# Gate rounds placed in the attention block's tail, and w2 read as f32 by the expert tiles

### What does this kernel compute?

```
x: [2, 8192, 1024] f32
x = x + attention(layernorm(x), qk, ov)            # causal, one head of width 1024
x = x + ffn(layernorm(x))

attention: scores = xn @ qk @ xn.T / 32, causal softmax, @ xn @ ov
ffn:   scores  = softmax(xt @ gate_w.T)                    # 16 experts
       keep 2 of 4 groups by their maximum, then top 4 experts
       y = sum over the 4 of  score * (silu(xt @ w1[e]) * (xt @ w3[e])) @ w2[e]   # inner width 512
       z = (silu(xt @ ws1) * (xt @ ws3)) @ ws2             # shared, inner width 1024
       return y + z
```

### What does the change do?

The two blocks become one: each engine runs its attention program and goes on to its second one. The gate's steps become entries of the order of work behind the last attention job, among the ways out of slots 14 and 15; the reciprocal deviations are made in two parts (slots 0 to 11, 12 to 15). The transposed low part goes to a buffer LOT of its own; the transposed high part of the first four slots lies in XIN, that of the others in two alternating rooms. The normalised rows have four buffers instead of six. The conversion in memory covers w1 and w3 alone (64 pieces, at two thirds of the rate); w2 is gathered from its f32 image by a DMA that casts. The first shared residual sum moves behind the sort's masks, and the shared down products 1 to 3 all behind the sort.

```diff
-NCONV = NEXP * WCOL // CVW
+NCONV = NEXP * 8192 // CVW
-CONV_RATE = {0: 1.4, 1: 1.45, 2: 1.45, 3: 1.4, 4: 1.3, 5: 1.2, 6: 2.0, 7: 0.0}
+CONV_RATE = {0: 0.95, 1: 0.97, 2: 0.97, 3: 0.93, 4: 0.87, 5: 0.8, 6: 1.34, 7: 0.0}
...
     order += [("ll", j - 1), ("pt", j - 1), ("pv", j - 2)]
     after(j)
-    order.append(("pv", j - 1))
-    for d in range(1, 6):
-        after(j + d)
+    order += [("fnorm", 14), ("rstd", 0), ("gw", 0), ("gn", 0), ("pv", j - 1), ("ftp", 14), ("fnorm", 15), ("gh", 0),
+              ("gn", 1), ("fov", 14), ("ftp", 15), ("gh", 1), ("fov", 15), ("lo", 0), ("gn", 2), ("lo", 1), ("gl", 0)]
+    for m in range(2, NSLOT):
+        if m + 1 < NSLOT:
+            order.append(("gn", m + 1))
+        order += [("gh", m), ("lo", m), ("gl", m - 1)]
+        if m == 5:
+            order.append(("rstd", 1))
+    order.append(("gl", NSLOT - 1))
...
-    w_img = nc.dram_tensor("w_img", [NEX2, 128, WCOL], F32, kind="ExternalInput").ap()
+    w_img = nc.dram_tensor("w_img", [NEX2, 128, 8192], F32, kind="ExternalInput").ap()
+    w2_img = nc.dram_tensor("w2_img", [NEX2 * 128, 4096], F32, kind="ExternalInput").ap()
-    wb2 = nc.dram_tensor("wb2", [NEX2 * 128, 4096], BF16).ap()
...
         def ffn_sync(s):
+            s.wait_ge(qk_done, len(JOBS))
+            s.wait_ge(pv_done, FIRST[7])
             s.dma_start(GWF, gwt_img).then_inc(gw_in, 16)
+            s.wait_ge(pt_done, len(JOBS))
             s.dma_start(TABS[:, :], tabs[:, 0:NTAB - 128]).then_inc(tab_in, 16)
...
-                s.wait_ge(s2_in[h], 16)
-                s.dma_start(wb2[rows_of, :], WBS[h][:, 8192:WCOL]).then_inc(sh_out, 16)
...
-                        g.dma_start(WB[i % 4][:, 8192:WCOL], wb2[rows_of, :]).then_inc(w2_in[i % 4], 16)
+                        g.dma_start(WB[i % 4][:, 8192:WCOL], w2_img[rows_of, :]).then_inc(w2_in[i % 4], 16)
...
-                    g.indirect_dma_start(WB[i % 4][:, 8192:WCOL], None, wb2[0:NW, :], ix,
+                    g.indirect_dma_start(WB[i % 4][:, 8192:WCOL], None, w2_img[0:NW, :], ix,
                                          bounds_check=last, oob_is_err=False).then_inc(w2_in[i % 4], 16)
...
             def split(m):
                 lane = m % 2
+                w.wait_ge(qk_done, len(JOBS))
+                w.wait_ge(pv_done, FIRST[7])
                 w.wait_ge(t_norm, m + 1)
-                w.wait_ge(t_hi, m - 2)
-                w.wait_ge(xn_out[m % 6], 16 * (m // 6))
+                w.wait_ge(t_hi, m - 3)
+                w.wait_ge(xn_out[m % 4], 16 * (m // 4))
                 v.tensor_copy(xrow(m), scr(lane)).then_inc(t_split, 1)
                 w.wait_ge(t_split, 2 * m + 1)
-                w.wait_ge(g_mm, m - 1)
+                w.wait_ge(t_lo, m - 1)
                 v.tensor_sub(xlo(lane), scr(lane), xrow(m)).then_inc(t_split, 1)
 
             def lo_evict(m):
                 w.wait_ge(t_lo, m + 1)
-                v.tensor_copy(xlo(m % 2), LOP[:, :]).then_inc(t_loev, 1)
+                w.wait_ge(g_mm, m - 1)
+                v.tensor_copy(lot(m), LOP[:, :]).then_inc(t_loev, 1)
...
             for m in range(NSLOT):
                 hot(m)
-                if m == 5:
-                    zadd(0)
+            zadd(0)
...
             for m in range(NSLOT):
                 sort(m)
-                if m == 7:
-                    shared_down(1)
-            shared_down(2)
-            shared_down(3)
+            for tt in range(1, NFS):
+                shared_down(tt)
...
-            block.tensor(ffn_tensor)
+            block.tensor(run_tensor)   # att_tensor, then ffn_tensor; so for each engine
```

More of the change, by code:

```diff
@@ L272, in build_program @@
         C_NRM, C_TMD, C_ALPHA, C_RSUM, C_RL = 48, 52, 54, 57, 59
-        C_RSTD, C_NMR = 64, 80
+        C_RSTD, C_NMR = 32, 96
         def lncell(n, k, count=1):
@@ L480, in att_gpsimd @@
                         w.wait_ge(u_norm, NUNIT)
-                        g.dma_start(WS[0][:, 8192:WCOL], w_img[NEXP][:, 8192:WCOL]).then_inc(s2_in[0], 16)
+                        g.dma_start(WS[0][:, 8192:WCOL], w2_img[(NEXP) * 128:(NEXP + 1) * 128, :]).then_inc(s2_in[0], 16)
                         w.wait_ge(qk_done, FIRST[7])
@@ L485, in convert @@
         def convert(g, c):
-            n, lo = c // 6, (c % 6) * CVW
+            n, lo = c // 4, (c % 4) * CVW
             src = w_img[n][:, lo: lo + CVW]
             rows = slice(n * 128, (n + 1) * 128)
-            dst = wb13[rows, lo: lo + CVW] if lo < 8192 else wb2[rows, lo - 8192: lo - 8192 + CVW]
-            g.dma_start(dst, src).then_inc(cv_done, 16)
+            g.dma_start(wb13[rows, lo: lo + CVW], src).then_inc(cv_done, 16)
         def att_vector(v):
@@ L573, in fov @@
                 v.bn_aggr(MV[:, 2 * m: 2 * m + 2], FST[:, :]).then_inc(f_bn, 1)
+            shift, weights, split, lo_evict, take_logits = gate_vector(v, w)
             for what, k in ORDER:
@@ L594, in att_vector @@
                     fov(k)
+                elif what == "rstd":
+                    shift(k)
+                elif what == "gw":
+                    weights()
+                elif what == "gn":
+                    split(k)
+                elif what == "lo":
+                    lo_evict(k)
+                elif what == "gl":
+                    take_logits(k)
         def att_scalar(s):
@@ L671, in ftp @@
                 s.copy(FT[:, :], PSTP[:, :]).then_inc(f_tev, 1)
+            scale, gnorm, evac = gate_scalar(s, w)
             for what, k in ORDER:
@@ L691, in att_scalar @@
                     ftp(k)
+                elif what == "rstd":
+                    scale(k)
+                elif what == "gn":
+                    gnorm(k)
+                elif what == "gh":
+                    evac(k)
         def att_tensor(t):
@@ L785, in fov @@
                 ins.then_inc(f_mm, 1)
+            tp_hi, tp_lo, logits = gate_tensor(t, w)
             for what, k in ORDER:
@@ L801, in att_tensor @@
                     fov(k)
[L803 to L808, removed]
+                elif what == "gh":
+                    tp_hi(k)
+                elif what == "lo":
+                    tp_lo(k)
+                elif what == "gl":
+                    logits(k)
         pan.close()
         attn.close()
+        WBS = WS
+        APRS = sb("APRS", [128, 4096], BF16)
+        EXPS = sb("EXPS", [128, GT], F32)
+        GSC = sb("GSC", [128, GT], F32)
+        POSI = sb("POSI", [128, TOPK * NSLOT], I32)
+        CK = sb("CK", [128, TOPK * NSLOT], F32)
+        WIX = sb("WIX", [128, NTILE], I32)
+        sb("PAD", [128, 48], F32)
+        XF = sb("XF", [128, 8 * NT], BF16)
         SIL = sb("SIL", [128, 1024], F32)
-        WBS = WS
-        XF = sb("XF", [128, 8 * NT], BF16)
         WB1 = sb("WB1", [128, WCOL], BF16)
-        XIN = sb("XIN", [128, 4 * D], BF16)
-        APRS = sb("APRS", [128, 4096], BF16)
         SCR = sb("SCR", [128, 2 * D], F32)
         XLO = sb("XLO", [128, 2048], BF16)
+        XIN = sb("XIN", [128, 4 * D], BF16)
         TABS = sb("TABS", [128, NTAB - 128], F32)
@@ L825, in build_program @@
         LOG = sb("LOG", [128, GT], F32)
-        EXPS = sb("EXPS", [128, GT], F32)
-        GSC = sb("GSC", [128, GT], F32)
-        POSI = sb("POSI", [128, TOPK * NSLOT], I32)
         TOK = sb("TOK", [128, NTILE], I32)
-        CK = sb("CK", [128, TOPK * NSLOT], F32)
-        WIX = sb("WIX", [128, NTILE], I32)
         MS, SELF2, ONEHOT, SELB = LOG, EXPS[:, :].bitcast(BF16), XLO[:, 0:TOPK * GT], XLO[:, 1024:1024 + GT]
@@ L836, in build_program @@
         WIXF, EI, TRIF = SCR[:, 0:2 * NTILE], SCR[:, 1280:1280 + NTILE], SCR[:, D + 128:D + 256]
-        XRL = WB1[:, 6 * D:12 * D]
+        XRL, LOT = WB1[:, 6 * D:10 * D], WB1[:, 10 * D:12 * D]
         HOTB, HOTJ, TOKV = WB1[:, 0:2048], WB1[:, 2048:2048 + 16 * NTILE], WB1[:, 3328:3328 + 32 * NTILE]
@@ L861, in build_program @@
         SORT = RANK[:, 288:288 + 2 * NTILE]
-        APR = [(APRS, XF)[g % 2][:, 0:4096] for g in range(4)]
+        APR = [APRS[:, :]]
         WB = [XF[:, 4096:4096 + WCOL], WB1[:, :], WBS[0][:, :], WBS[1][:, :]]
@@ L877, in xrow, with xf_room, lot @@
         def xrow(m):
-            return XRL[:, (m % 6) * D:(m % 6 + 1) * D]
+            return XRL[:, (m % 4) * D:(m % 4 + 1) * D]
+        def xf_room(m):
+            if m < NFS:
+                return b3(XIN[:, :], 512)[:, :, m * 128:(m + 1) * 128]
+            return b3(XF[:, :], NT)[:, 2 * (m % 2):2 * (m % 2) + 2, 1536:2048]
         def xfs(dch, m):
-            at = (m // 4) * 4096 + dch * 512 + (m % 4) * 128
+            if m < NFS:
+                return XIN[:, dch * 512 + m * 128: dch * 512 + (m + 1) * 128]
+            at = (2 * (m % 2) + dch // 4) * NT + 1536 + (dch % 4) * 128
             return XF[:, at: at + 128]
+        def lot(m):
+            return LOT[:, (m % 2) * D:(m % 2 + 1) * D]
         def scr(lane):
@@ L929, in build_program @@
         r_rank, r_pos, r_wix = sem("r_rank"), sem("r_pos"), sem("r_wix")
```

(117 more changed lines are left out.)

### What did one profiled run look like?

The page is one execution under the profiler, slowest core; times in us unless marked ns, Lnnn a source line. Parts: engine busy times, 40 slices in busy tenths (PEclk is TensorE's granted clock), DMA queues, the critical chain, the costliest instruction groups (busy, mean ns, idle before and its releaser), DMA issues.

```text
span 1579.7 us, 25445 instructions; the slowest of 8 cores (1552.0 to 1579.7 us)
## 1 busy us (share of the span) xinstructions
PE 1377.4 (87%) x8280; PEld 709.4 (45%) x8428; DVE 823.8 (52%) x1458; ACT 554.7 (35%) x928; POOL 370.2 (23%) x433
## 2 busy tenths in 40 slices
PE   4788999999998878879747869999989999987996
PEld 2344444444544434434345335554545555543452
DVE  5534545655645645655456744443434443431898
ACT  5643435445435535463254222111212212222231
POOL 0000010100000000001000025454445455523662
PEclk9999999999999989999955989999999999998998
DMA  9466799999998776799934455595695587597898
GB/s 229 141 124 124 143 141 140 127 138 135 156 136 131 145 153 117 157 174 153 147 97 171 150 204 181 159 378 180 213 347 165 190 300 214 136 315 263 288 324 288
DMA packets 109344, 295.06 MB, mean 187 GB/s; under 512 B 43104, under 2 KB 50784, under 8 KB 103200
## 3 DMA queue, kind: packets, MB, share of 16 engines
q0 software_dynamic: 55232, 178.25, 53.1%
q1 hardware_dynamic: 53984, 115.18, 23.3%
HBM read 484.85 MB, written 110.62 MB: 377 GB/s over the span
## 4 chain that ended last, share of the span: by engine, by line
PE 37%; DMA 6%; issue 3%; DVE 3%; ACT 1%; another core or an unknown queue 0%; DVEq 0%; POOL 0%; ACTq 0%; POOLq 0%
PE H L1476 20%; PE YP L1509 7%; PE XTP L1451 2%; PE YP L1493 2%; PE H L1386 2%; DMA WS<-ys_d,POSI 2%; DMA XF<-wb,WIX 2%; DMA XF<-wb 1%; DMA WS<-wb,WIX 1%; PE ATP L1461 1%; PE LOP L1356 1%; PE YP L1401 1%; DVE XLO L1082 1%; DVE ACC L1240 1%; PE YP L1369 1%
## 5 line engine op out<-in xcount | busy, mean ns | idle before, releaser
L1254 DVE TENSOR_TENSOR SCR<-SIL,H 128x512 bf16<-128x512 f32 x103 | 70.7, 687 | 296.5 <-PE H L1476 288.1
L491 POOL DMA_DIRECT2D wb<-w_img x96 | 49.5, 518 | 657.9 <-PE PS_SO L738 377.9
L1476 PE MATMUL H<-WS,SCR 128*128 128x512 bf16 x796 | 185.2, 383 | 12.2 <-issue 7.8
L1476 PE MATMUL H<-XF,SCR 128*128 128x512 bf16 x499 | 117.8, 387 | 12.8 <-DMA XF<-wb,WIX 5.0
L1476 PEld LDWEIGHTS H<-WS,SCR 128*128 128x128 bf16 x816 | 78.2, 99 | 97.6 <-issue 14.7
L1333 ACT ACTIVATE SIL<-H 128x512 f32<-128x512 f32 x103 | 61.5, 597 | 170.6 <-PE H L1476 150.3
L761 PE MATMUL PS_PV<-WS 128*128 128x512 bf16 x500 | 116.7, 382 | 1.2 <-issue 0.2
L554 DVE SCALAR_TENSOR_TENSOR ACC<-ACC,SM,PS_PV 128x1024 f32<-128x1024 f32 x56 | 71.7, 1280 | 79.9 <-PE PS_PV L761 79.6
L761 PE MATMUL PS_PV<-VP,WS 128*128 128x512 bf16 x413 | 95.0, 379 | 0.6
L992 POOL DMA_INDIRECT XIN<-xn_d,TOK x79 | 76.3, 965 | 52.7 <-issue 48.5
L520 DVE TENSOR_REDUCE SM<-PS_SO 128x1 f32<-128x1024 f32 (+1 forms) x42 | 50.9, 1211 | 71.7 <-PE PS_SO L738 71.6
(11 more groups left out here) (238 smaller groups left out, 2510.0 us busy)
## 6 DMA issues: line engine op xcount, KB each, us to landing
wb<-w_img POOLq DMA_DIRECT2D x96, 512.0 KB, 11.5
WS<-x_seq SPq DMA_DIRECT2D x42, 512.0 KB, 8.2
ys_d<-APRS SPq DMA_DIRECT2D x40, 512.0 KB
ys_d<-XF SPq DMA_DIRECT2D x39, 512.0 KB
STG<-x_seq SPq DMA_DIRECT2D x19, 512.0 KB, 9.1
out<-ACC SPq DMA_DIRECT2D x16, 512.0 KB
XOWNF<-x_own SPq DMA_DIRECT2D x10, 512.0 KB, 9.7
WS<-x_own SPq DMA_DIRECT2D x8, 512.0 KB, 3.8
```

What stands on the lines that cost most here:

```text
L491: g.dma_start(dst, src).then_inc(cv_done, 16)
L1254: v.tensor_mul(two(AB, i, 512), sil(i), H3[i % 2][:, :]).then_inc(h_mul, 1)
L1476: ins = t.matmul(ps_h[:, :], two(XT, x, 1024)[:, dch * 128:(dch + 1) * 128], WB[b % 4][:, off + dch * 512: off + (dch + 1) * 512], start=( ...
```

### What were the times without the change?

| | before |
|---|---|
| time, median of 3 runs (range) | 1594.89 us (1588.3 to 1596.23) |
| the profiled execution's own time | 1581.28 us |
| its span on the slowest core (core 2) | 1579.7 us |
| spans of the other cores | 1552.0 to 1577.9 us |
| mean granted TensorE clock, by core | 0.938 to 0.946 |
| PE / PEld / DVE / ACT / POOL busy | 87% / 45% / 52% / 35% / 23% |
| DMA queue q0 (software) / q1 (hardware), share of 16 engines | 53.1% / 23.3% |
| conversions, wb<-w_img: count, KB each, median from issue to landing | 96, 512.0 KB, 11.5 us |
| last residual sum of attention ends; first gate row's high part is cast | 788.6 us; 802.5 us |

### What happened to the run time?

The kernel now needs 1.1% more time.

The changed kernel took 1610.15 us (median of four runs, 1607.85 to 1613.09) against 1594.54 us before: a ratio of 1.0106, 95% interval 1.0073 to 1.014. It is about 16 us slower. The forecast was 1578 us, faster.

What follows compares the result with a forecast made beforehand. The prediction held that TensorE between attention and the expert tiles is bound by waits, not its own work. Gate -20 us, attention -2 us and exposed w2 loads +5 us net -17 us: 1578 us, range 1558 to 1600.

Steps and rivals of the forecast that it cites:

- a load is issued three to four tiles ahead, so most of the extra is hidden: Tile stage: about 19 expert loads of w2 read 2 MB instead of 1 MB, mostly hidden behind tiles of about 5.8 us.
- the exposed part: Start of the tiles and shared tiles, where PE already waits on weights: the larger w2 loads add 5 us.
- The strongest way to slower: Cast loads miss their tiles: 19 expert loads each 2 us late, 10 us at shared tiles, about 1623 us; slower 0.14.
- The gate's sum: Between attention and the expert tiles: 12 us of idle time plus 8 us in the gate rounds, -20 us.
- the idle stretch before the gate: TensorE idles 16.0 us from attention's last row block to the gate's first split row; 12 us counted as saved.
- faster rounds: 16 gate rounds lose 17.6 us because subtracting the low part waits for earlier logits; 8 us counted as saved.
- Attention without 32 conversions: Taking 32 of 96 conversions out of attention, where PE waits on engines rather than DMA, saves 2 us.

### Why was the prediction wrong?

The main cause of the measured outcome is the w2 half: gathering w2 as f32 costs 35 to 38 us, and it outweighs a gain of 18 to 22 us from the rest of the change, the gate's new place above all (the first figure of each from the ratios to the kernel before, the second from the medians). Shown by undoing it: with w2 converted to bf16 in memory again and all else kept the kernel took 1569.2 us, 0.9885 of the kernel before (0.9849 to 0.9921), where the whole change took 1610.15 us, 1.0106 (1.0073 to 1.014). The w2 half alone, put on the kernel before, took 1632.3 and 1640.8 us against 1591.3.

**The step that failed: "a load is issued three to four tiles ahead, so most of the extra is hidden", with 5 us as the exposed part.** It measured 32.8 us in the tile stage (469.7 us before, 502.5 after, median of the cores) and 4 us in the shared products behind it; with bf16 rows again the tile stage came back to 470.6 us. Two things were wrong in the step. First, the DMA share of 0.70 to 0.75 over 100 us was read as room. The loads come in bursts, so that average is made of stretches at full load and stretches of little work, as the DMA's busy share of core 2 before the change shows (950 to 1400 us in 40 slices of 11 us, in tenths; 9 is 90% or more):

```profile
DMA  7444348999955469479993459544898499475559
```

In the trace's packet records of core 7, one w2 row (recorded at the 8 KB it writes) took a median of 309 ns as bf16 and 625 ns as f32, with means of 351 and 788 ns: per load of 128 rows on 16 engines that is 2.8 against 6.3 us. With 19 expert loads that makes some 66 us more of full DMA time.

Second, the lead was counted for the w2 load itself. That load is nearly always in time; behind it in the same Pool queue stand the gathers of the tiles' token rows, which every tile needs. One of them, issued at 1244.95 us, took 25.6 us to land, over four tiles of 5.8 us: the packet records show its rows only after those of a w2 load that ran from 1255 to 1264 us. PE waited 32.4 us for rows on the slowest core, where before the change it was 0.2 us; over the eight cores it was 14.4 to 32.4 against 0 to 2.7 us.

With the cast kept but half of each w2 load left out from the fifth tile on the kernel took 1576.7 us, and the waits for rows on its slowest core fell to 15.0 us, 13.0 of them in the first burst, at the start of the tiles, where the loads were whole. So there is no fixed price of a casting load; the cost goes with its size. That run halved bytes and casts alike, and it is the packet times that name the bytes: a w2 row of 16 KB read with a cast took 625 ns, a w1/w3 row of 16 KB without one 614 to 624 ns. Whether the rows would come in time from a queue of their own was not tested.

The Trainium skill, in "DMA: Bandwidth & Descriptors", section "Two DMAs through the same engine are not ordered", says that within one queue of one DMA engine descriptors start in order. The trace agrees: the gather's rows, issued at 1244.95 us, move from 1262 to 1268 us, behind a w2 load issued before them. The same page, section "SWDGE vs HWDGE vs iDMA", says that a casting DMA can only be issued from GpSimd; no run here shows that. By it these loads could not be moved to SyncE's queue as they are.

**The strongest way to slower came nearest.** The prediction named cast loads that miss their tiles, 48 us of loss, 1623 us, and gave slower a chance of 0.14. The mechanism differs in what is late (rows rather than w2), the size was near (35 to 38 us). The row to believe was already there: before the change PE waited 1.6 us near 1070 us and 5.0 us near 1180 us for weights. The prediction took these two waits for the start of the tiles; they stand in the middle of the tile stage, where it counted the loads as hidden.

**The gate's sum was right by luck, its terms were not.** Forecast were 12 us from the idle stretch before the gate and 8 us from faster rounds, 20 in all. From the last attention product to the last logits the kernel went from 89.8 to 69.4 us, which is 20.4 us. But the 15 rounds between the first and the last logits took 38.4 us instead of 53.9, 15.5 us of it: a round is 2.6 us where it was 3.6. Before the change VectorE stood idle in each round until the logits of an earlier row were done (its waits, 808 to 860 us):

```profile
DVE XLO L1078 <- PE YP L1369: 17.1, 14, 1.3
```

With a buffer of its own for the transposed low part this wait is gone, and VectorE now sets the round: it is busy 19.2 of 20 us from 800 to 820 us, where it was busy 13.3. PE is busy 16.5 of 20 us there instead of 12.2, at a granted clock of 0.67 instead of 0.50. The buffer was not timed alone.

The idle stretch hardly shrank: PE waits 14.2 us for the split rows where it waited 16.0. VectorE's waits in the changed kernel, 745 to 800 us, show why:

```profile
DVE TRIB L1117 <- DMA SCR<-tabs: 11.4, 1, 11.4
DVE ACC L560 <- PE PS_PV L785: 3.8, 2, 2.3
```

and so do its DMA issues, 760 to 785 us (KB each, us to landing):

```profile
TABS<-tabs SPq DMA_DIRECT2D x1, 208.5 KB, 21.2
SCR<-tabs SPq DMA_DIRECT2D x1, 64.0 KB, 22.1
```

VectorE takes the tables before it splits the first row, and they now come while the shared expert's weight loads fill the engines (share 1.01 from 760 to 780 us); the same small loads landed in 2.4 and 2.5 us before, when they were issued after it. The prediction saw this wait and left 4 of the 16 us for it; it was 11.4.

**Attention without 32 conversions: -2 us forecast.** The last attention product starts 3.6 us earlier than before, and 12.0 us earlier than with w2 converted again. Since the cores of one run differ by up to 27 us there, only the sign is fairly sure. That is all the w2 half gives back for its 33 us in the tiles and 4 us in the shared products behind them.

### What carries over to other kernels?

A mean DMA share over a long stretch says nothing of room when the loads come in bursts: read it in slices as short as the lead of the buffers, and count everything that stands behind a load in its queue, above all the small transfers that every step needs. Work moved out of a stage that does not wait for DMA gains little there (the 32 conversions gave back 4 to 12 us), and it costs where a queue feeds the critical engine: 66 us more of DMA time cost 33 us in the tiles. And when two changes are made together, time each alone: here one was worth 18 to 22 us and the other cost 35 to 38.

### What did the runs show of the hardware?

A DMA that casts f32 to bf16 took the time of the bytes it reads: 625 ns a row for 16 KB read and 8 KB written, against 614 to 624 ns for a bf16 row of 16 KB and 309 ns for one of 8 KB (medians in the tile stage, core 7). Rows that a gather skips, because their index lies out of bounds, still left a packet of 4 bytes of 8.5 ns each. With 60 of 79 tiles loading nothing that is 15,360 rows and 8 us of the 16 engines' time; with half of the later w2 loads left out the whole run had 38,208 packets under 512 B instead of 42,048, fewer by 60 times 64. And a separate hardware queue did not shield a small load: 64 KB issued from SyncE, behind 208.5 KB in the same queue, took 22.1 us while the shared expert's casting loads ran on the Pool's queue, and 2.4 us without them. From 768 to 780 us the packet records hold 115 packets of 16 KB from the Pool's queue and 114 of 1.7 KB from SyncE's: about one for one, so that the small load went at the pace of the large one.
